# One subtraction moved from GpSimd to VectorE, two loads swapped in the DMA queue, one reduction moved by two slots

## What was changed

q's low part (rest minus middle part, 128x512) is computed by VectorE at the start of slot 6, and no longer by GpSimd at the end of slot 5. SyncE issues the load of q's stack in the same iteration, after that of k's, and then the shift rows of the first half; before, the shift rows came first and q's load after them. VectorE takes the absolute maximum of a batch's normalised rows after the maxima of slot 1 of the next iteration, and no longer after those of slot 7.

```diff
@@ SyncE @@
             def steps(rnd, unit):
-                load_shift(Batch(rnd, unit, 2), 0)
-                load_stacks(Batch(rnd, unit, 1), "q")
                 load_x(Batch(rnd, unit, -1))
...
                 store_parts(Batch(rnd, unit, 0), "k")
                 store_parts(Batch(rnd, unit, 0), "q")
                 load_stacks(Batch(rnd, unit, 0), "k")
+                load_stacks(Batch(rnd, unit, 0), "q")
+                load_shift(Batch(rnd, unit, 1), 0)
@@ GpSimd @@
                     cut(Batch(rnd, unit, late), pair)
-                    if slot == 5:
-                        low(pool, nc.gpsimd, Batch(rnd, unit, 0), "q")
@@ VectorE @@
+            def low(b, n):
+                if not b.real:
+                    return
+                reached(dve, mid_ready[n], b, 1, 1)
+                nc.vector.tensor_tensor(parts[n][:, 2, :], rest[n][:], parts[n][:, 1, :], ALU.subtract)\
+                    .then_inc(low_ready[n], 1)
...
                     if slot == 5:
-                        low(dve, nc.vector, b0, "k")
+                        low(b0, "k")
                         remainder(b0, "q")
+                    if slot == 6:
+                        low(b0, "q")
...
-                    if slot == 7 and b4.real:
-                        reached(dve, xn2T_copied, b4, 1, 1)
-                        nc.vector.tensor_reduce(keep["xmax"][:, b4.n:b4.n + 1], keep["xnT"][:, :, b4.n * S:(b4.n + 1) * S],
+                    if slot == 1 and b5.real:
+                        reached(dve, xn2T_copied, b5, 1, 1)
+                        nc.vector.tensor_reduce(keep["xmax"][:, b5.n:b5.n + 1], keep["xnT"][:, :, b5.n * S:(b5.n + 1) * S],
                                                 XY, ALU.max, apply_absolute_value=True).then_inc(xmax_taken, 1)
```

More of the change, by code:

```diff
@@ L408, in pair_at @@
             return (slot - first) % SLOTS, (first + (slot - first) % SLOTS) // SLOTS
[L410 to L416, removed]
         S_FIRST, ST_FIRST, PV_FIRST = 11, 18, 20
@@ L755, in steps @@
             def steps(rnd, unit):
-                nxt, b0, b1, b2, b3, b4 = (Batch(rnd, unit, k) for k in range(-1, 5))
+                nxt, b0, b1, b2, b3, b4, b5 = (Batch(rnd, unit, k) for k in range(-1, 6))
                 for slot in range(SLOTS):
```

## The computation

```python
q, k, v = proj(layernorm(x), Wq, bq), proj(ctx, Wk, bk), proj(ctx, Wv, bv)   # 16 heads of 16
q = q * cos + rotate_half(q) * sin
k = k * cos + rotate_half(k) * sin
scores = einsum('bhqd,bhkd->bhqk', q, k) / sqrt(16)
scores = where(abs(i - j) <= 50, scores, -1e9)
out = softmax(scores) @ v
x = x + tanh(g_xattn) * (out @ Wo.T + bo)
# feed-forward: x is scaled by max(abs(layernorm(x))) over everything, and so on
```

## Baseline

| what | before |
|---|---|
| median of 3 runs | 1411.48 us (1404.42 to 1416.85) |
| profiled execution | 1405.53 us, span 1403.8 us |
| PE busy | 1195.9 us, 85% |
| DVE busy | 1202.3 us, 86% |
| ACT busy | 837.5 us, 60% |
| POOL busy | 587.1 us, 42% |
| DVE busy in 300:400, 400:500, 500:600 us | 91.68, 90.45, 90.79 us |
| PE busy in the same | 89.45, 86.92, 88.57 us |
| mean granted clock of TensorE | 0.941 |

### Its profile

One profiled execution on the slowest core, in us unless ns is written; L12 is line 12 of the kernel. 1 busy time (PEld: TensorE's weight loads), 2 busy tenths in 40 slices (PEclk: granted clock), 3 DMA queues, 4 the chain that ended last, 5 costly groups with the idle time before them and its releaser, 6 DMA issues. The chain is left out here.

```text
span 1403.8 us, 27833 instructions
## 1 busy us (share of the span) xinstructions
PE 1195.9 (85%) x8960; PEld 807.6 (58%) x8992; DVE 1202.3 (86%) x3570; ACT 837.5 (60%) x1336; POOL 587.1 (42%) x1392
## 2 busy tenths in 40 slices
PE   3367898988888888888888767999899979977998
PEld 2245676776766766666676543444333334436887
DVE  5678998999999899899989736998899989997886
ACT  2225665656666565657565545664676779993332
POOL 1127787778778787778777640000000000000000
PEclk7679999999999999999999988999999999998999
DMA  3174856566666667575757311222455455556774
GB/s 113 34 161 108 180 137 159 137 159 148 149 157 149 153 144 158 138 158 139 169 127 170 85 38 45 112 91 111 151 188 187 170 179 193 188 179 203 234 237 164
DMA packets 132369, 207.27 MB, mean 148 GB/s; under 512 B 11159, under 2 KB 97050, under 8 KB 126106
## 3 DMA queue, kind: packets, MB, share of 16 engines
q1 hardware_dynamic: 132250, 205.86, 53.6%
HBM read 125.60 MB, written 79.69 MB: 146 GB/s over the span
## 5 line engine op out<-in xcount | busy, mean ns | idle before, releaser
L596 ACT ACTIVATE probs<-psum 128x356 f32<-128x356 f32 x512 | 210.2, 464 | 246.4 <-PE psum L852 246.4
L707 DVE CUSTOM_DVE_ANT_0 psum<-psum,band 128x178 f32<-128x178 f32 x1024 | 317.2, 372 | 40.1 <-PE psum L835 38.5
L1014 PE MATMUL psum<-xnT,w_upT 128*128 (+1 forms) x1152 | 260.8, 384 | 19.1 <-DVE maxima L1238 8.8
L527 POOL TENSOR_SCALAR_AFFINE_SELECT probs<-probs 128x154 f32<-128x154 f32 (+1 forms) x512 | 214.3, 426 | 146.9 <-ACT probs L596 141.0
L835 PE MATMUL psum<-k_stack,q_stack 96*128 96x178 bf16 x1024 | 143.2, 251 | 88.0 <-issue 57.2
L1014 PEld LDWEIGHTS psum<-xnT,w_upT 128*128 128x128 f16 x1152 | 109.7, 99 | 170.0 <-issue 32.2
L536 POOL TENSOR_SCALAR_AFFINE_SELECT probs<-probs 128x254 f32<-128x254 f32 (+1 forms) x512 | 189.1, 393 | 0.0
L835 PEld LDWEIGHTS psum<-k_stack,q_stack 96*128 96x128 bf16 x1024 | 76.5, 100 | 145.4 <-issue 86.6
L707 DVE DVE_READ_ACCUMULATOR2_ANT smax<- 128x1 f32 x1024 | 142.7, 139 | 0.0
L1614 PE MATMUL psum<-w_downT,xnT 128*128 128x256 f16 x1152 | 128.1, 275 | 16.0 <-DVE xnT L1564 16.0
L1014 PE MATMUL psum<-xnT,w_gateT 128*128 (+1 forms) x576 | 125.9, 382 | 8.7 <-DVE xnT L1087 8.7
(11 more groups left out here) (189 smaller groups left out, 2283.7 us busy)
## 6 DMA issues: line engine op xcount, KB each, us to landing
k_parts_scratch<-k_parts SPq DMA_DIRECT2D x32, 384.0 KB, 2.6
q_parts_scratch<-q_parts SPq DMA_DIRECT2D x32, 384.0 KB, 2.6
k_stack<-k_parts_scratch SPq DMA_DIRECT2D x32, 384.0 KB, 5.1
q_stack<-q_parts_scratch SPq DMA_DIRECT2D x32, 384.0 KB, 6.0
gate_scratch<-g_stage SPq DMA_DIRECT2D x16, 768.0 KB, 3.3
g_in<-gate_scratch SPq DMA_DIRECT2D x16, 768.0 KB, 4.6
sig_scratch<-w_gateT SPq DMA_DIRECT2D x32, 384.0 KB, 2.3
sig_again<-sig_scratch SPq DMA_DIRECT2D x32, 384.0 KB, 3.4
```

Source lines behind the costliest of these rows:

```text
L527: nc.gpsimd.affine_select(out=t[:, :, 0:n], in_=t[:, :, 0:n], pattern=[[0, 2], [1, n]], compare_op=ALU.is_ge, fill=0.0, base=WINDOW - off, ...
L596: nc.scalar.activation(ring_tile(probs, b, pair, c)[:].rearrange("p e j -> p (e j)"), scoreT_bank[c][:, 0:2 * SPAN], ACT.Exp, scale=DK ** ...
L707: ins = nc.vector.tensor_tensor_reduce(out=mine, in0=mine, in1=keep["band"][:, t, :], scale=1.0, scalar=-3e38, op0=ALU.add, op1=ALU.max, a ...
L1014: last = nc.tensor.matmul(bank[:], weights[wp][:, c * I + f * P:c * I + (f + 1) * P], x_parts[:, c, bass.ds(j * (2 * TILE) + xp * TILE, TI ...
```

## Timing with the edit

Run time stayed within half a per cent, down by 0.4%.

| what | before | after |
|---|---|---|
| median of 19 runs | 1410.78 us | 1404.77 us |
| ratio | | 0.996, 95% interval 0.9945 to 0.9974 |
| profiled execution | 1405.53 us | 1406.41 us |
| DVE busy | 1202.3 us | 1215.9 us |
| PE busy | 1195.9 us | 1214.5 us |

(One of the 19 runs of after, 1485.89 us at a granted clock of 0.822, was disturbed and is not in the ratio.)

A forecast was written before the change was run, and what follows sets the result against it. VectorE and TensorE were both taken as nearly always busy, so only waits holding both count. Earlier q loading gives 0.7 us times 31, the other three terms zero: about 21 us off 1411.5, so 1390 us, range 1370 to 1410.

The forecast's parts named there:

- What bounds the loop: Attention loop: VectorE busy about nine tenths of each 100 us, TensorE little less, so only waits holding both are worth time.
- The wait for q's load: First scores of a batch: most of VectorE's 0.9 us wait an iteration; loading q about 2 us sooner removes 0.7 to 0.8 us.
- The three other terms "as zero together": VectorE's added low part, the maximum moved out of slot 7 and the shorter small subtraction, counted together as zero.
- the low part (+0.66 us): q's low part, moved from GpSimd to VectorE, costs VectorE 0.66 us, as k's does.
- the moved maximum: The 0.68 us maximum leaves slot 7 for the gap ahead of k's rotation, 0.89 us an iteration, and nearly fits.
- the shift subtraction: Small subtraction for the negated maxima's low part: 1.03 us beside GpSimd's low part, should become short; VectorE's surplus there pays little.
- The other side: First shift rows queue behind two stack loads: 1.5 us stall an iteration, less 0.7 gained, 1435 us; slower by over 1%: 0.10.

## Afterwards

### Why the gain was a quarter of the forecast

The kernel gained 6 us where 21 were forecast, because q's low part, 0.69 us on VectorE, went onto the stretch in which VectorE is the limit, and took back what the earlier load of q had won there. With only that operation cut to 8 of its 512 columns the changed kernel took 1382.5 us and not 1404.8; at full clock an iteration was 0.37 us shorter, which makes half of these 22 us, and the rest goes with a clock that no longer dropped.

**What bounds the loop: right, but drawn too evenly.** The forecast said that neither engine rests long. An iteration in fact has two stretches. From q's rotation to slot 7 VectorE is the limit: TensorE waits there for its maxima, 0.42 us an iteration before the change and 1.50 us after it. From the output projection to the next rotation of k TensorE is the limit, and VectorE waits 1.2 us an iteration after the change. Before it, TensorE too waited once in that stretch, 0.25 us for the maxima ahead of k's projection, in every iteration at full clock. TensorE's timeline of the kernel before:

```profile
532.03 0.33 PE L835 MATMUL psum<-k_stack,q_stack 96*128 96x178 bf16 x2 [0.26 <-DVE smax L707]
```

**The wait for q's load: it went, but was smaller than the forecast had it.** The forecast took 0.7 to 0.8 us an iteration off. VectorE's wait for scores fell from 0.80 us to nothing that the trace shows, but only 0.52 us of it stood at the batch's first scores: 0.41 us in the iterations at full clock and 0.67 us in those with a drop of the granted clock, which had a further 0.71 us at later scores. (The first scores also start 8.1 us after the load was issued, not 7.8 us as the forecast has it; nothing in the sum rests on that.) It was wrong on what would do it. The swap of the loads was not needed for VectorE's wait: with q's low part moved alone, loads in the old order, the kernel took 1399.5 us (ratio 0.989, 0.986 to 0.992) and this wait was 0.05 us. There q's low part, ready some 2.5 us sooner, no longer held up the store, and with it k's load; q's load then landed in 5.0 us and not 6.0.

**The three other terms "as zero together": the step that failed.** The forecast set the low part (+0.66 us), the moved maximum (0.68 us) and the shift subtraction, which took 1.03 us beside GpSimd's low part and was to become short, against each other and called the sum zero. The first lies in VectorE's stretch and the two others in TensorE's. The forecast saw that what VectorE saves in TensorE's stretch pays little, and still let it stand against the whole low part. The sum had to be taken for each stretch. By durations and waits of VectorE, in us an iteration (differences of the means over 27 iterations):

```
VectorE's stretch:   wait for scores -0.80, low part +0.69, k's remainder +0.32
TensorE's stretch:   shift operations -0.56, wait ahead of k's rotation -0.66,
                     new wait for the output projection +0.94
sum                  -0.07
```

The first line is +0.21, and more at full clock, where the wait in it was 0.41 us: the stretch in which VectorE is the limit, from q's rotation to the output projection, went there from 10.97 to 11.35 us. (Over all 27 iterations it went from 11.51 to 11.39 us: before, the drops of the clock fell into it, and after the change mostly behind it.) In the second, most of what VectorE saved came back as waiting; what did not is TensorE's own wait of 0.25 us for the maxima ahead of k's projection, and from the output projection to the next rotation of k it went at full clock from 7.59 to 7.34 us. This is the worth of the shift operations of slot 7, which became 0.65 us shorter at full clock, and not of the moved maximum: TensorE's wait of 0.25 us is gone too where only the low part was moved, and in the changed kernel with the maximum taken back to slot 7. So at full clock the change lost 0.38 us in one stretch and won 0.25 us in the other. The move of the maximum is worth nothing that can be measured: with it taken back to slot 7 the kernel took 1403.7 us (0.994, 0.991 to 0.996).

**A term that wasn't in the sum: k's remainder.** It went from 0.75 to 1.07 us. Earlier scores make VectorE reach it while GpSimd still adds q's rotation products, and in 25 of the 27 iterations it then ends 0.55 us after GpSimd does, wherever in GpSimd's addition it began; in the other two VectorE began first. Time won ahead of it is lost in it. With GpSimd's addition cut to 8 columns it took 0.80 us, an iteration at full clock was 0.27 us shorter, and the kernel took 1391.4 us, ratio 0.988 against 0.996. The row that shows the same thing on the shift subtraction, 1.03 us beside GpSimd's low part, was among those that the forecast rests on; it was used for the operation that went away and not asked of the others. The Trainium skill, SBUF — State Buffer, section "SBUF: two separate sides", says that a VectorE operation with two SBUF inputs and a GpSimd operation that reads SBUF take a shared pair of ports for the whole instruction, and the other blocks. The trace agrees: in both cases VectorE's operation, which began second, ended only after GpSimd's, k's remainder 0.55 us behind it and the shift subtraction 0.03 us.

**The other side: the mechanism is real, its place was elsewhere.** The strongest danger named was that the shift rows would queue behind two stack loads, at 1435 us. With only the loads swapped that is what happened: 1444.7 us, with 2.33 us an iteration spent in waiting for 4 KB of shift rows. In the whole change q's parts are ready sooner, and 0.14 us are left of it. TensorE's idle time for q's load, 0.84 us an iteration with the low part moved alone, does go with the swap, but the swap of the loads gains nothing here: the low part alone is faster than the whole change by intervals that do not overlap, 0.986 to 0.992 beside 0.9945 to 0.9974. How much of that half per cent is the longer remainder (0.19 us an iteration between the two traces), and how much the 0.14 us for the shift rows, no run tells apart.

**Where the 6 us come from.** The iterations at full clock are no shorter (22.61 us, before 22.49). The drops of the clock are fewer: 6 of 27 iterations for 11, and the median of the runs' mean granted clock is 0.947 for 0.937 to 0.941. I read the gain as coming from there. It is not shown: it is a reading of one profile each, between which the time did not fall, and the runs of one kernel are not ordered by this clock (the changed kernel took 1409.5 us at 0.961 and 1398.5 us at 0.951). No run isolates it.

### What to carry to other kernels

Split an iteration where the engine that others wait for changes, and sum the change within each stretch: an operation moved off one stretch pays for one moved onto another only as far as somebody waited for it there (here 0.25 us of 0.65, at full clock). Before an operation is moved between engines, look at what shares a port or a queue with it: a short operation that ran long beside it is the sign, and after the move the same can befall others. When transfers run in a chain of stores and loads, making the first part ready sooner helps; reordering them without that only chooses which one lands late.

### What the hardware showed that was not expected

**VectorE's subtraction and GpSimd's addition hold each other up, both ways.** The timeline of after, two places, all engines:

```profile
522.60 0.71 DVE L685 TENSOR_TENSOR k_sin<-k_cos,k_parts 128x512 f32<-128x512 f32 x1
522.75 1.69 POOL L507 TENSOR_TENSOR q_cos<-q_cos,q_sin 128x512 f32<-128x512 f32 x1
...
567.23 1.27 POOL L507 TENSOR_TENSOR q_cos<-q_cos,q_sin 128x512 f32<-128x512 f32 x1
567.27 1.78 DVE L685 TENSOR_TENSOR k_sin<-k_cos,k_parts 128x512 f32<-128x512 f32 x1
```

The one that starts first keeps its time. Where VectorE led by 0.15 us it took 0.71 us and GpSimd 1.69; where GpSimd led by 0.04 us it took 1.27 us and VectorE 1.78, ending 0.55 us after it.

**The granted clock drops in the middle of the loop, and behind other waits after the change than before.** Of the kernel before, TensorE's timeline and then the windows around it (us, PE, PEld, DVE, ACT, POOL busy, granted clock, DMA share, GB/s):

```profile
491.99 0.47 PE L852 MATMUL psum<-q_stack,k_stack 98*128 98x178 bf16 x4
494.28 0.48 PE L835 MATMUL psum<-k_stack,q_stack 96*128 96x178 bf16 x4 [1.81 <-issue]
494.59 0.77 PE L852 MATMUL psum<-q_stack,k_stack 98*128 98x178 bf16 x4
```

```profile
492.00:494.30 2.30, 0.49 (x6) 0.30 (x5) 2.02 (x8) 1.34 (x3) 1.67 (x6) 1.00 1.08 229
494.30:498.30 4.00, 4.00 (x36) 2.97 (x37) 2.83 (x16) 2.35 (x6) 2.97 (x5) 0.57 0.38 131
```

TensorE idled 1.81 us for q's stack; then the clock stood near its lower level, 1.2 of 2.4 GHz, for most of 4 us, and the same four transposed score matmuls took 0.77 us and not 0.47. All 11 drops of before began at the end of such a stall, of 1.64 to 2.38 us, or within 1.6 us behind it. But eight more iterations had stalls of 1.63 to 2.39 us and no drop, so the stall alone doesn't decide it. In the kernel after, all six drops came at another place, where TensorE waits for the maxima behind q's low part; the same waits stand in the 21 iterations without a drop. TensorE's timeline and the windows of after:

```profile
436.67 0.33 PE L834 MATMUL psum<-k_stack,q_stack 96*128 96x178 bf16 x2 [0.56 <-DVE smax L697]
437.27 0.33 PE L834 MATMUL psum<-k_stack,q_stack 96*128 96x178 bf16 x2 [0.27 <-DVE smax L697]
437.72 3.51 PE L809 MATMUL psum<-WoT,attT 128*128 128x256 f32 x8
```

```profile
435.70:437.50 1.80, 0.97 (x8) 0.52 (x8) 1.76 (x10) 1.80 (x5) 1.80 (x6) 1.00 0.30 92
437.50:440.90 3.40, 3.28 (x10) 2.65 (x9) 1.55 (x10) 0.22 (x1) 0.98 (x3) 0.51 1.08 243
```

The output projection took 3.51 us at the lower level, and 1.89 us at full clock; it stands at the head of the stretch where TensorE is the limit. An iteration with a drop was 1.65 us longer after the change, and 1.47 us of it lay from the output projection to k's rotation (8.81 us for 7.34); before, it was 1.19 us longer. The kernel with q's low part cut had no drop, though its TensorE waited 28.5 us for maxima over the 680 us, more than the 21.5 us of before. What starts a drop no run here isolates.
